# A two-layer gated block on eight cores: 64 rows a head in the merged attention stage, five experts split in it, no constant products behind it

## What was changed

Every head now has a strip of 64 rows of its own: three terms of 16 rows (query high, high, low against key high, low, high), one row for the maximum, and the rest unused. A block of 128 rows holds an even and an odd head. One array `q` and one array `k` replace q1, q2, k1 and k2, and the queries are turned eight heads at a time. A score group takes four products of 49 rows, one for each head, where it took two of 128 rows. A fifth expert is split in "at"; in "ex1" the low halves of the other three are made by VectorE, two ahead of each update, where GpSimd made them. The constant products are gone, and the routing no longer waits for the exponentials until its fourth step.

```diff
-M_PIECES = {"at": range(0, 3 * 4), "ex1": range(3 * 4, 3 * E1)}
+M_PIECES = {"at": range(0, 3 * 5), "ex1": range(3 * 5, 3 * E1)}
+M_LOW_BY = ["pool" if j in M_PIECES["at"] else "dve" for j in range(3 * E1)]
...
-DIAGONAL = 128 + PAD
+STRIP = 128 // 2
+TERMS = 3 * HD1
...
-    core.q1, core.q2 = (keep(n, [S, B, H1 // HG, HG * DIAGONAL], F16) for n in ("q1", "q2"))
+    core.q = keep("q", [S, B, H1 // 2, 2 * STRIP], F16)
...
-                 ("cst", 1, 5): 1, ("cst", 1, 8): 1}
+                 ("cst", 1, 5): 1, ("cst", 1, 8): 1, ("cst", 1, 11): 1, ("sst", 0, 1): 1, ("sst", 0, 3): 1}
 M_LOWS_AFTER = {("cq1T", 0, 0): 4, ("cst", 0, 2): 2, ("cst", 0, 5): 1, ("cst", 0, 8): 1, ("cst", 0, 11): 1, ("cst", 1, 2): 1,
-                ("sxr", 0, 0): 1, ("shalf", 0, 0): 1}
-STEADY_AFTER = {("spv", 1, 3): 3, ("shT", 1, 0): 2, ("swo", 1, 1): 9, ("shn", 1, 0): 3, ("srouter", 1, 0): 6}
+                ("sxr", 0, 0): 1, ("shalf", 0, 0): 1, ("shalf", 1, 0): 3}
...
+        def of_head(h, rows):
+            return slice(h % 2 * STRIP, h % 2 * STRIP + rows)
+        def query(qT, n, h, rows):
+            return qT[of_head(h, rows), n % 2, h // 2 % NC * S:(h // 2 % NC + 1) * S]
+        def head(c, i):
+            return H1 // 2 * (c // 2) + 2 * i + c % 2
...
                     if what in ("cq1T", "cq2T"):
...
-                            pe.wait_ge(m_ready, at("cmax", b, j * HG + HG - 1))
-                        for i in range(HG):
-                            last = pe.transpose(bank[:].bitcast(F16)[:, i * S:(i + 1) * S],
-                                                own_block((q1, q2)[what == "cq2T"], b, j, i), idh)
+                            pe.wait_ge(m_ready, at("cmax", b, 2 * HG * (j + 1) - 1))
+                        for i in range(NC):
+                            last = pe.transpose(bank[:].bitcast(F16)[:, i * S:(i + 1) * S], q[:, b, NC * j + i, :], idh)
...
                     if what == "cst":
-                        pe.matmul(bank[0:CP, 0:W], k1[:, b, c, keys], q1T[:, at("cq1T", b, c) % 4, :], start=True, stop=False)
-                        pe.matmul(bank[0:CP, 0:W], k2[:, b, c, keys], q2T[:, at("cq2T", b, c) % 4, :], start=False, stop=True)\
-                          .then_inc(st_written, 1)
+                        for i in range(HG):
+                            h = head(c, i)
+                            last = pe.matmul(bank[0:CP, i * S:(i + 1) * S], k[of_head(h, TERMS + 1), b, h // 2, t * CP:(t + 1) * CP],
+                                             query(q2T, n, h, TERMS + 1), start=True, stop=True)
+                        last.then_inc(st_written, 1)
...
                     if what == "sst":
                         pe.matmul(bank[0:S, 0:W], causal_heads[:, 0:S], ident_scaled[:], start=True, stop=False)
-                        pe.matmul(bank[0:S, 0:W], kT[:, b, 0, j, :], q1T[:, n % 4, :], start=False, stop=False)
...
-                        pe.matmul(bank[0:S, 0:W], kT[:, b, 1, j, :], q2T[:, n % 4, :], start=False, stop=True)\
+                        for i in range(HG):
+                            h = head(j, i)
+                            last = pe.matmul(bank[0:S, i * S:(i + 1) * S], kT[of_head(h, TERMS + 1), b, h // 2, :],
+                                             query(q2T, at("sq2T", b, j // 2), h, TERMS + 1), start=False, stop=(i == HG - 1))
...
-                    for n in range(STEADY_AFTER.get((what, b, j), 0)):
-                        pe.wait_ge(sprobs_ready, B * NC)
-                        pe.matmul(banks["score"][0][0:S, 0:W], causal_heads[:, 0:S], ident_scaled[:], start=True, stop=True)
...
-                pool.wait_ge(p_ready, FC)
-                for j in M_PIECES["ex1"]:
-                    mixture_low(core, pool, j)
...
                 def rest_of_best(n):
...
-                        dve.wait_ge(exp_ready, 1)
                         dve.tensor_copy(sel[:], eq[:])
-                        step(dve.scalar_tensor_tensor(out=l2[:], in0=eq[:], scalar=-MASKED, in1=l2[:], op0=ALU.mult,
+                        step(dve.scalar_tensor_tensor(out=l3[:], in0=eq[:], scalar=-MASKED, in1=l2[:], op0=ALU.mult,
...
                 def chosen():
+                    dve.wait_ge(exp_ready, 1)
...
                     if e >= 1:
+                        for j in M_PIECES["ex1"][2 * (e - 1):2 * e]:
+                            mixture_low(core, dve, j)
                         update(e - 1)
```

More of the change, by code:

```diff
@@ L814, in __init__ @@
         self.core, self.inp = core, core.inp
-        core.k1, core.k2 = (keep(n, [128, B, H1 // HG, C], F16) for n in ("k1", "k2"))
+        core.k = keep("k", [128, B, H1 // 2, C], F16)
         core.v = keep("v", [CP, B, CT, H1, VW])
@@ L820, in __init__ @@
         core.k_moved = st.sem("k_moved")
-        (self.rest_in, self.k_written, self.k_hi, self.k_lo, self.k2_filled, self.v_written, self.v_made) = (
-            st.sem(n) for n in "rest_in k_written k_hi k_lo k2_filled v_written v_made".split())
+        (self.rest_in, self.k_written, self.k_hi, self.k_lo, self.k_filled, self.v_written, self.v_made) = (
+            st.sem(n) for n in "rest_in k_written k_hi k_lo k_filled v_written v_made".split())
     def at(self, *event):
@@ L838, in place_keys @@
     def place_keys(self, sp, i):
[L840 to L844, removed]
+        for h in (2 * i, 2 * i + 1):
+            of, pairs = slice(h * HD1, (h + 1) * HD1), slice(h // 2, H1 // 2, H1 // 2 // DC)
+            for n, half in enumerate((self.khi, self.klo, self.khi)):
+                first = h % 2 * STRIP + n * HD1
+                sp.dma_start(self.core.k[first:first + HD1, :, pairs, :], half[of, :, :, :]).then_inc(self.core.k_moved, 16)
     def pe(self, pe, event, part=None):
@@ L1347, in mixture_high, with wait_low @@
     eng.activation(core.m_split[e][:, 0, n, :], core.m_staged[:, e % M_STAGED, n, :], ACT.Copy).then_inc(core.m_high, 1)
+def wait_low(core, eng, n):
+    for by in ("pool", "dve"):
+        after(eng, core.m_low[by], M_LOW_BY[:n].count(by))
 def mixture_low(core, eng, j):
@@ L1387, in first @@
[L1387 to L1403, removed]
+    def turned(half, what):
+        return [(what, half // 2, half % 2)] if 0 <= half < 2 * B else []
@@ new lines, in attention_order @@
+    order = [("cx", 0, 0), ("cx", 1, 0), ("cq", 0, 0), ("cq1T", 0, 0)]
+    order += [e for i in range(HG) for e in of(0, "cmax", HG, i)] + of(1, "cmax", HG, 0) + of(1, "cmax", HG, 1) + [("cq1T", 0, 1)]
+    order += of(1, "cmax", HG, 2) + of(1, "cmax", HG, 3) + of(2, "cmax", HG, 0) + [("cq2T", 0, 0)] + of(2, "cmax", HG, 1)
+    for g in range(len(groups) + 1):
+        odd = g % 2
+        order += of(g, "cst", CT, 0) + (of(2, "cmax", HG, 2) if g == 0 else []) + of(g + 3, "cmax", HG, 0) * (g > 0)
+        order += fill.get((g, 0), []) + of(g, "cst", CT, 1) + (of(2, "cmax", HG, 3) if g == 0 else []) + of(g + 3, "cmax", HG, 1) * (g > 0)
+        order += turned((g + 1) // 2, "cq2T") * odd + fill.get((g, 1), []) + of(g, "cst", CT, 2)
+        order += (of(3, "cmax", HG, 0) + of(3, "cmax", HG, 1)) * (g == 0)
+        order += of(g - 1, "cpv", HG, 0) + of(g + 3, "cmax", HG, 2) + of(g - 1, "cpv", HG, 1) + fill.get((g, 2), [])
+        order += of(g + 3, "cmax", HG, 3) + of(g - 1, "cpv", HG, 2) + turned(g // 2 + 2, "cq1T") * (1 - odd)
+        order += of(g - 1, "cpv", HG, 3) + fill.get((g, 3), [])
@@ new lines, in attention_order @@
+    order += [("sst", 0, 0), ("sxr", 1, 0), ("smax", 0, 3), ("sst", 0, 1), ("sx", 1, 0), ("sq2T", 0, 1), ("spv", 0, 0), ("sst", 0, 2),
+              ("sqk", 1, 0), ("spv", 0, 1), ("sst", 0, 3), ("sturn", 1, 0), ("spv", 0, 2), ("spv", 0, 3), ("shalf", 1, 0),
+              ("sout", 0, 0), ("sq1T", 1, 0), ("skT", 1, 0), ("shT", 0, 0), ("smax", 1, 0), ("smax", 1, 1), ("skT", 1, 1),
+              ("sq1T", 1, 1), ("sv", 1, 0), ("sq2T", 1, 0), ("smax", 1, 2), ("sst", 1, 0), ("smax", 1, 3), ("sst", 1, 1),
+              ("swo", 0, 0), ("swo", 0, 1), ("sq2T", 1, 1), ("spv", 1, 0), ("sst", 1, 2), ("spv", 1, 1), ("sst", 1, 3),
+              ("shn", 0, 0), ("spv", 1, 2), ("spv", 1, 3), ("srouter", 0, 0), ("sout", 1, 0), ("shT", 1, 0), ("swo", 1, 0),
+              ("swo", 1, 1), ("shn", 1, 0), ("srouter", 1, 0)]
@@ L1459, in l1_attention_stage @@
         qf = st.sb("qf", [S, B, D])
-        q1T, q2T = (st.sb(n, [128, 4, W], F16) for n in ("q1T", "q2T"))
+        q1T, q2T = (st.sb(n, [128, 2, W], F16) for n in ("q1T", "q2T"))
         pT = st.sb("pT", [CP, 2, CT, W])
@@ L1498, in bank_of, with flat, places, first_two @@
             return banks[n][BANK_ORDER[n].index(bank_event(what, b, j)) % BANK_COUNT[n]]
[L1500 to L1509, removed]
+        def flat(a, b):
+            return a[:, b].rearrange("p c w -> p (c w)") if a is q else a[:, b, :]
+        def places(a, b):
+            return flat(a, b).rearrange("p (h w) -> p h w", w=STRIP)
+        def first_two(a, b):
+            return places(a, b)[:, :, 0:2 * HD1].rearrange("p h (two d) -> p h two d", two=2)
+        def third(a, b):
```

(73 more changed lines are left out.)

89 lines of the change are left out of this document (40 added, 49 removed).

## The computation

```python
x = x + tanh(g_xattn[0]) * L0_xattn(ctx, layernorm(x), mask)
x = x + tanh(g_ffn[0]) * L0_ffn(layernorm(x))            # 16 experts, each picks tokens
x = x + tanh(g_xattn[1]) * L1_xattn(layernorm(x), ctx, ctx)
x = x + tanh(g_ffn[1]) * L1_ffn(layernorm(x))

# L1_xattn: 16 heads of 16, 112 queries, 375 keys
q = (query @ Wq + bq); k = (key @ Wk + bk); v = (value @ Wv + bv)    # split in heads
attn = softmax(einsum('bhqd,bhkd->bhqk', q, k) * 16 ** -0.5)
out = einsum('bhqk,bhkd->bqhd', attn, v).reshape(B, Nq, 256) @ Wo + bo

# L1_ffn: causal self attention with rotary positions, then 8 experts, top 2
h = x + attention(rmsnorm(x, attn_norm_w), wq, wk, wv, wo, freqs_cis)    # 16 heads of 16
logits = rmsnorm(h, ffn_norm_w) @ router_w
topv, topi = top_k(softmax(logits), 2); topv = topv / sum(topv)
out = h + sum over e of combine[:, e] * (silu(xt @ w1[e]) * (xt @ w3[e])) @ w2[e]
```

## Baseline

| what | before |
|---|---|
| median of 3 runs | 400.71 us (397.52 to 400.9) |
| profiled execution | 397.8 us; span of its slowest core 395.9 us |
| TensorE products (PE) busy, share of that span | 345.3 us, 87% |
| weight loads (PEld) | 282.2 us, 71% |
| VectorE (DVE) / ScalarE (ACT) / GpSimd (POOL) | 221.2 / 186.8 / 147.3 us |
| spans of the eight cores | 385.5 to 395.9 us, mean granted clock 0.873 to 0.912 |
| first and last product of "at" on core 0 | about 221 us, 316 us |
| products of "ex1" on core 0 | 317.7 us to the end |

### One profiled run, no edit

How to read it: one execution, slowest core, us unless ns; L and a number is a source line. 1 busy time by engine, 2 the same in 40 slices (tenths; PEclk the granted TensorE clock), 3 DMA queues, 4 the chain that set the end, 5 groups by cost and what they waited for, 6 DMA issues and landing times. The chain is left out here.

```text
span 395.9 us, 7545 instructions; the slowest of 8 cores (385.5 to 395.9 us)
## 1 busy us (share of the span) xinstructions
PE 345.3 (87%) x2850; PEld 282.2 (71%) x2850; DVE 221.2 (56%) x486; ACT 186.8 (47%) x426; POOL 147.3 (37%) x84
## 2 busy tenths in 40 slices
PE   0989876893999999999996489999989986999996
PEld 0544654652898889888884258887768576999996
DVE  3487765537734656436423376754545366677743
ACT  2476652222574656657451735553535143454430
POOL 2000141100767768776730277422000056444400
PEclk9999998565799999999999569988978896888887
DMA  5598500960159999999990345400000054150000
GB/s 140 153 325 281 194 2 20 258 207 1 37 192 269 272 290 336 308 306 303 297 277 9 109 148 172 141 20 2 2 0 2 0 161 128 33 161 2 1 2 23
DMA packets 37035, 55.24 MB, mean 140 GB/s; under 512 B 2666, under 2 KB 27656, under 8 KB 36872
## 3 DMA queue, kind: packets, MB, share of 16 engines
q1 hardware_dynamic: 36472, 54.53, 46.0%
q10 hardware_dynamic: 528, 0.24, 0.3%
HBM read 53.38 MB, written 0.23 MB: 135 GB/s over the span
## 5 line engine op out<-in xcount | busy, mean ns | idle before, releaser
L776 POOL TENSOR_TENSOR w_first<-w_staged,w_first 128x1024 f16<-128x1024 f32 x32 | 69.7, 2200 | 54.9 <-ACT w_first L767 54.9
L1354 POOL TENSOR_TENSOR m_split<-w_staged,m_split 128x1024 f16<-128x1024 f32 x24 | 51.1, 2136 | 45.5 <-ACT m_split L1347 29.6
L1284 PE MATMUL ex_yb<-w_second,ex_h 128*128 128x256 f32 x256 | 59.2, 384 | 0.2 <-DVE ex_yf L1175 0.2
L1284 PEld LDWEIGHTS ex_yb<-w_second,ex_h 128*128 128x128 f32 x256 | 47.4, 190 | 6.2 <-issue 0.5
L1272 PE MATMUL ex_hid<-ex_xT,w_first 128*128 128x128 f16 x768 | 47.8, 225 | 0.9 <-ACT ex_xT L1216 0.8
L1272 PEld LDWEIGHTS ex_hid<-ex_xT,w_first 128*128 128x128 f16 x768 | 45.2, 101 | 3.6 <-issue 3.4
L1229 ACT ACTIVATE ex_h<-ex_hid,b 128x128 f32<-128x128 f32 x128 | 36.5, 368 | 18.0 <-PE ex_hid L1272 18.0
L1180 DVE SCALAR_TENSOR_TENSOR ex_y<-ex_yf,ex_slot_gate,ex_y 128x256 f16<-128x256 f32 x16 | 28.9, 1807 | 9.3 <-ACT ex_y L1243 9.3
L2089 PE MATMUL ex_z<-hT,m_split 128*128 128x224 f16 x192 | 27.6, 289 | 3.7 <-DVE ex_p L2011 3.6
L1175 DVE TENSOR_TENSOR ex_yf<-ex_yb,b 128x256 f32<-128x256 f32 x16 | 6.8, 425 | 40.5 <-PE ex_yb L1284 40.5
L2089 PE MATMUL ex_u<-hT,m_split 128*128 128x224 f16 x192 | 27.1, 285 | 1.2 <-PEq L107 1.2
(11 more groups left out here) (334 smaller groups left out, 621.0 us busy)
## 6 DMA issues: line engine op xcount, KB each, us to landing
w_staged<-in_w SPq DMA_DIRECT2D x16, 1024.0 KB, 15.2
w_second<-in_w SPq DMA_DIRECT2D x16, 1024.0 KB, 13.3
w_staged<-in_m_w SPq DMA_DIRECT2D x24, 512.0 KB, 5.8
b<-in_b SPq DMA_DIRECT2D x1, 2048.0 KB, 12.4
xa_wl<-in_w0l SPq DMA_DIRECT2D x1, 768.0 KB, 12.9
k<-khi SPq DMA_DIRECT2D x16, 46.9 KB, 7.0
ctx<-in_ctx SPq DMA_DIRECT2D x2, 281.2 KB
rows<-in_rows SPq DMA_DIRECT2D x1, 544.5 KB, 17.5
```

Of the source, the lines that this page charges most:

```text
L776: eng.tensor_tensor(core.w_first[:, e % RING, 1, at], core.w_staged[:, e % STAGES, at], core.w_first[:, e % RING, 0, at], ALU.subtract).th ...
L1284: last = pe.matmul(yb[0:SLOTS, 0:D], h[:, e % 2, f, :], core.w_second[:, e % RING, f * D:(f + 1) * D], start=(f == 0), stop=(f == FC - 1))
L1354: eng.tensor_tensor(core.m_split[e][:, 1, n, :], core.m_staged[:, e % M_STAGED, n, :], core.m_split[e][:, 0, n, :], ALU.subtract).then_inc ...
```

## Expected

The prediction took TensorE to bound the kernel where the change acts. Its terms, -6.5 - 4.5 + 0.5 + 2.5 + 0.5 = -7.5 us from 400.7, gave 393 us, range 386 to 399.

## On the chip

The kernel now needs 9.2% more time.

The changed kernel took 435.68 us (median of 4 runs, 433.85 to 438.04), the kernel before 399.71 us beside it: ratio 1.092, 95% interval 1.079 to 1.105. It is slower by about 36 us, where 393 us was forecast. The profiled execution took 434.2 us, its slowest core 432.4 us.

A forecast was written before the change was run, and what follows sets the result against it.

The forecast's parts named there:

- TensorE bounds the stage: Cross attention: TensorE's instructions follow each other almost without a gap, so TensorE sets the time where the change acts.
- A score group needs one wide product less, the turns are halved, together 9.6 us of work and 6.5 us of time: Both attentions: 0.20 us saved in each of 32 groups, 6.4 us, plus 3.2 us from turns; 6.5 of 9.6 us counted.
- The removed wide products are pure gain: Cross and self attention: unstated assumption; wide products taken out counted only as saving, 0.20 us per group.
- The constant products of the tail shorten no chain, but hold the clock, worth 2.5 us at the start of the experts: Tail: removing 23 idle-time fillers shortens no chain; TensorE pauses longer, experts begin at 1.2 GHz and lose 2.5 us.
- In the experts GpSimd no longer slows VectorE, -4.5 us, and nine subtractions on VectorE cost 0.5 us: Experts: most of 5.3 us returns with GpSimd free, 4.5 us; nine VectorE subtractions, 1.2 us each, add 0.5 us in all.
- The fifth expert's splits cost 0.5 us: Self attention: ScalarE and GpSimd now split a fifth expert there, adding 0.5 us.
- The way to slower: 49 rows in a strip do not hide their weight loads, the clock stays at 1.2 GHz, 406 us: Attention and first experts: no overlapped weight loads, 1.2 GHz longer, short products doubled, 406 us; any slower outcome had 0.10.

## Looking back

### Why the prediction was wrong

The main cause: TensorE ran the cross attention at its lower clock level, 1.2 GHz, because its products of scores and maxima now fill only 48 or 49 rows of the array. In the changed kernel that stage had a granted clock of 0.50 to 0.52 and took 80 to 82 us; before it was 0.84 and 54 us. The kernel before with nothing changed but those rows (49 of 128) took 440.2 us, where unchanged it took about 392 us beside it, ratio 1.122, with 89 us in that stage at a clock of 0.52; the changed kernel with all 128 rows took 406.8 us in place of 435.7. No height between 49 and 112 rows was tried, and the number of rows was not told apart from the place in the array where such a product lies.

The prediction's steps, one by one:

- *TensorE bounds the stage.* Right. From 240 to 260 us it was busy 19.55 us before and 19.04 us after.
- *A score group needs one wide product less, the turns are halved, together 9.6 us of work and 6.5 us of time.* The wide products did go, and the work counted in clock ticks fell about as forecast: length times granted clock went from 45 to 41 us in the cross attention and from 36 to 32 us in the self attention. The step that failed is the price: durations at 2.4 GHz were carried over to products of another height, as if the clock and the step from one product to the next stayed. Four products of 49 rows cost 0.60 us in place of 0.20. Of the 0.40 us more, 0.21 us is the clock (0.41 us with full rows at 1.2 GHz) and 0.19 us the change of height between neighbours. In place of -6.5 us came +26 us in the cross attention and +12 us in the self attention, on core 0.
- *The removed wide products are pure gain.* This was wrong too, and not named. Even with 128 rows the stage ran at 0.55 to 0.70 and took 61 to 74 us. With 24 constant products of 448 columns added to it the whole kernel became 7.8 us faster, 399.0 us. So part of the work taken out had kept the clock up. What is left over the kernel before in that run, 1.6%, was not taken apart; its stage's clock was 0.71 to 0.75, below 0.84.
- *The constant products of the tail shorten no chain, but hold the clock, worth 2.5 us at the start of the experts.* Right in kind, too large in size: with them put back the experts began at 2.4 GHz and gained about 1 to 1.5 us. The whole time did not move clearly (434.0 us in place of 435.7).
- *In the experts GpSimd no longer slows VectorE, -4.5 us, and nine subtractions on VectorE cost 0.5 us.* Right in kind, and the gain was larger than forecast. The experts took 73.4 us in place of 78.2 on core 0, and 62.7 in place of 67.8 on core 2, whose clock was 0.97 and 0.98, although they now began at 1.2 GHz. VectorE's split operation fell from 869 to 381 ns. Part of the gain came through the clock: behind TensorE's pauses the first 24 output products of the kernel before ran at 0.53, which is why they took 5.04 us and not 3.33. The nine subtractions took 1.22 us each as estimated, by luck: the 0.39 us for 224 columns that the estimate named gives 1.8 us by proportion.
- *The fifth expert's splits cost 0.5 us.* No run took this term by itself.
- *The way to slower: 49 rows in a strip do not hide their weight loads, the clock stays at 1.2 GHz, 406 us.* Half of this came true: the clock did stay low. That weight loads would no longer overlap did not: within a group, products of 49 rows start 0.11 us apart at 1.2 GHz, against 0.10 us for full ones. And the size was wrong, 406 us where 435.7 were measured, with 0.10 for the chance of any slower outcome. It was priced as a longer start of the stage; but the clock stayed at 0.50 until about 297 us, nearly the whole cross attention (224.8 to 304.4 us).

The Trainium skill (TensorE: Matmul & The Clock Gate, Part 1, "What's actually happening") says that the gate is set by how busy TensorE has been recently, and that throttled is the default. By that rule, with busy read as the profile's busy time, 19.04 us of 20 should have given what 19.55 gave (changed kernel and kernel before, from 240 to 260 us). The trace differs: 0.50 against 1.00. How many rows the products fill counted here, and the measurement decides.

### What to carry to other kernels

Cutting TensorE's products to fewer rows, or taking wide ones out, can cost more than it saves: read the granted clock of the stage first, and price the new products at both levels, 1.2 and 2.4 GHz, since a stage bound by TensorE may halve its speed. Before rebuilding a kernel round a smaller product, change the rows of the existing products alone and time that, even though its output is then of no use; here this one edit showed a loss of the same kind and size, 440.2 us. Each change of height between neighbouring products costs too, so count them; putting equal heights together was not tried here.

### What the runs showed of the hardware that was not expected

- Rows and clock: with products of 48 or 49 rows the granted clock of the changed kernel stayed at 0.50 from 240 to 297 us, with TensorE busy 95% and more. 24 full products of 448 columns mixed among them did not raise it (0.50, 92.8 us for the stage), while among products of 128 rows they did (from 0.55 to 0.70 up to 0.71 to 0.75).
- Change of height: four products of 48 rows by 112 columns with full ones around them took 0.34 us at 2.4 GHz where four of full height take 0.20, and 0.60 against 0.41 us at 1.2 GHz.
- More work, less time: 24 products that compute nothing took a kernel from 406.8 to 399.0 us.
- Two products in different strips of 64 rows began 0.02 us apart and ran side by side.
